# Router matmuls ahead of the expert outputs in the third unit of each step

## The chip, the cores and the metric

The kernel runs on one core of a Trainium2 chip. The metric is the device time of one execution in microseconds (us). Three runs of the kernel before took 1402.08, 1403.19 and 1403.73 us, median 1403.19.

The engines of the core work side by side, each through its own list of instructions in order: TensorE (PE, with its weight loads PEld), VectorE (DVE), ScalarE (ACT), GpSimd (POOL) and SyncE (SP, for transfers). They meet only at semaphores: an instruction raises a semaphore when it is done, and another engine's list stands at a wait until the number is reached.

## The reference

The model is one block on 128 sequences of 32 tokens with 128 features (4096 rows in all): cross attention to a context of 257 tokens, self attention, and four layers of a mixture of experts. The change touches only the last:

```python
def _moe_layer(x, rw, rb, g, b, w1, b1, w2, b2):
    logits = jnp.einsum('bsh,he->bse', x, rw) + rb
    probs = jax.nn.softmax(logits, axis=-1)
    vals, idx = jax.lax.top_k(probs, K)
    vals = vals / vals.sum(axis=-1, keepdims=True)
    mu = x.mean(axis=-1, keepdims=True)
    xc = x - mu
    xhat = xc * jax.lax.rsqrt((xc * xc).mean(axis=-1, keepdims=True) + EPS)
    xe = xhat[None] * g[:, None, None, :] + b[:, None, None, :]
    h = jax.nn.gelu(jnp.einsum('ebsh,ehf->ebsf', xe, w1) + b1[:, None, None, :], approximate=False)
    y = jnp.einsum('ebsf,efh->ebsh', h, w2) + b2[:, None, None, :]
    expert_out = x[None] + y
    comb = jnp.einsum('bsk,bske->bse', vals, jax.nn.one_hot(idx, E, dtype=x.dtype))
    return jnp.einsum('bse,ebsh->bsh', comb, expert_out)
```

There are 4 layers with 4 experts, 512 hidden features, and each row uses its best 2 experts. Every expert is computed for every row, and the weight of those not chosen is zero.

## The kernel before

The rows lie in 8 blocks of 512. A **step** is one block in one layer, so the mixture has 32 steps, numbered 0 to 31. A step has 4 **units**, one per expert e = 0 to 3. The function `unit(u, v, f, third, e, final)` is written once for each engine and says what that engine does in one unit. In it u is the expert worked on now, v the expert before it, f the next step and third the step after next. The four lists stand in the code by hand; no scheduler moves anything.

Values that need more than 16 bits are split in a high and a low half (f16 both), and each product is three matmuls. In one unit:

- PE: `hidden(u)` (L1736), 12 matmuls over 512 columns in 4 chunks, hidden features of u. In unit 1 it then transposes the normalised rows of f into the bank `tbk` (L1766). Then `outputs(v)`: a bias matmul (L1743) and 48 matmuls (L1754) of the expert before. In unit 2 it then does the 12 **router** matmuls for f (L1777) into the bank `lbk`.
- ACT: for each pair of chunks two gelus (gf, L1599) and a copy to the high half (gh, L1604). In unit 1 the high half of the next input (xh, L1609). In unit 3 a Tanh (th, L1612) on what routing left.
- POOL: the low half of the first two chunks, gl = gf - gh (L1586).
- DVE: in unit 0 it normalises f (xc, L1637). In unit 1 it takes moments of third (`deviations`: L1623, L1627, and a Newton iteration, L38 to L53). Then in every unit the low half of the last two chunks (gl, L1649). In unit 1 the low half of f's input, xl = tbk - xh (L1712), which raises the semaphore d_xl. Then `combine(v)` (L1663), four additions of expert v to the rows hs. In unit 2 then `route(f)` (L1673 to L1699), 14 small operations that rank the 4 experts. In unit 3 the weights comb (L1719, L1722).

Waits that matter here: the router matmuls wait for d_xl of f, route waits for them (d_lg), the Tanh waits for the end of route (d_r), combine waits for outputs(v) (d_y), the second half of outputs(v) waits for DVE's low half of v, and outputs(v) waits for the combine of two experts before, since there are two output banks.

In steps 1 to 6 ACT (L1354, L1357) and DVE (L1364, L1368) also make the high and low halves of two experts' weights of later layers per step, at the end of units 0 and 2. Before step 7 PE waits for the last of them.

Of the kernel before, what the change touches and what calls it, by code (L numbers as in the profile page):

```python
# [27 lines left out]
def wait(eng, sem, value):  # L28

    if not isinstance(value, int) or value > 0:  # L30
        eng.wait_ge(sem, value)
# [34 lines left out]
def build(nc, x, ctx, mask, Wq, bq, Wk, bk, Wv, bv, Wo, bo, W_qkv, b_qkv, W_out, b_out,  # L66
# [17 lines left out]
    with ExitStack() as whole:  # L84
# [1385 lines left out]
        with ExitStack() as S:  # L1470
# [98 lines left out]
            with nc.Block() as block:  # L1569
# [46 lines left out]
                def _(dve):  # L1616
                    def deviations(f):

                        base = LNS * f.n
                        mv, rs, rw = mv4[f.m2], rs4[f.m2], rw4[f.m2]  # L1620
                        dve.wait_ge(d_acc, 4 * E * f.n + 4 * E)
                        for k in range(4):
                            dve.bn_stats(st4[:, k, :], hs[:, f.tile(k), :].rearrange("p a c -> p (a c)")).then_inc(d_ln, 1)  # L1623
                        dve.wait_ge(d_ln, base + 4)
                        dve.memset(turn[:, :], 0.0)
                        for k in range(4):
                            dve.bn_aggr(mv[:, k, :], st4[:, k, :]).then_inc(d_ln, 1)  # L1627
                        dve.wait_ge(d_ln, base + 8)
                        inverse_deviation(dve, seed, rs[:, :], rw[:, :], rt4[:, :], mv[:, :, 1], d_ln, base + 8)

                    def normalise(f, final):

                        mv, rs = mv4[f.m2], rs4[f.m2]
                        dve.wait_ge(d_ln, LNS * f.n + LNS)
                        wait(dve, d_xT, f.n)
                        for k in range(4):
                            dve.tensor_scalar(xc[:, k, :], hs[:, f.tile(k), :].rearrange("p a c -> p (a c)"),  # L1637
                                              mv[:, k, 0:1], rs[:, k:k + 1], ALU.subtract, ALU.mult).then_inc(d_x, 1)
                        if final:

                            blk = bass.ds(4 * f.block, 4)
                            dve.wait_ge(d_x, 4 * f.n + 4)
                            dve.tensor_tensor(hs[:, blk, :], hs[:, blk, :], xs[:, blk, :], ALU.add).then_inc(d_sum, 1)

                    def low_half(u):
                        h = FC // 2
                        dve.wait_ge(d_hi, 2 * u.n + 2)
                        wait(dve, d_y, u.n - 1)
                        dve.scalar_tensor_tensor(gl[u.m2][:, h:FC, :], gf[u.m2][:, h:FC, :], 1.0, gh[u.m2][:, h:FC, :],  # L1649
                                                 ALU.mult, ALU.subtract).then_inc(d_loD, 1)  # L1650
# [50 lines left out]
                    def unit(u, v, f, third, e, final):  # L1701
                        if f and e == 0:
                            if not u:
                                deviations(f)
                            normalise(f, final)
                        if third and e == 1:
                            deviations(third)
                        if u:
                            low_half(u)
                        if f and e == 1:  # L1710
                            dve.wait_ge(d_xh, f.n + 1)
                            dve.tensor_tensor(xl[f.m2][:, :], tbk[:, :], xh[f.m2][:, :], ALU.subtract).then_inc(d_xl, 1)  # L1712
                        if v:
                            combine(v, final)
                        if f and e == 2:
                            route(f)
                        if f and e == 3:

                            dve.tensor_scalar(sel2[:, :, :], sel[:, :, :], 0.5 / WS, None, ALU.mult).then_inc(d_comb2, 1)  # L1719
                            dve.wait_ge(d_comb2, f.n + 1)  # L1720
                            dve.wait_ge(d_th, f.n + 1)
                            dve.scalar_tensor_tensor(comb[f.m2][:, :, :], th[:, :, :], 1.0, sel2[:, :, :],  # L1722
                                                     ALU.add, ALU.mult).then_inc(d_comb, 1)
                    steps(dve, unit, low_weights, lead=True)

                @block.tensor
                def _(pe):
                    def hidden(u):

                        if u.e == 0:  # L1730
                            pe.wait_ge(d_xl, u.step.n + 1)
                        x = (xh, xl, xh)
                        for c in range(FC):
                            wait(pe, d_g, FC * (u.n - 1) + c + 1)
                            for k, part in enumerate((0, 0, 1)):
                                last = pe.matmul(hb[c][:, :], w1p[:, u.step.expert(u.e), part, c * P:(c + 1) * P].rearrange("p a f -> p (a f)"),  # L1736
                                                 x[k][u.step.m2][:, :], start=(k == 0), stop=(k == 2))
                            last.then_inc(d_h, 1)

                    def outputs(v):  # L1740
                        wait(pe, d_acc, 4 * v.n + (ACC0 - 4))
                        le = v.step.expert(v.e)
                        pe.matmul(yb[v.m2][:, :], pick[:, le, :].rearrange("p a m -> p (a m)"),  # L1743
                                  b2p[:, :].unsqueeze(1).broadcast_to((P, 4, D)), start=True, stop=False,
                                  skip_group_check=True)
                        for c in range(FC):
                            if c == 0:
                                pe.wait_ge(d_loP, v.n + 1)
                            if c == FC // 2:
                                pe.wait_ge(d_loD, v.n + 1)  # L1750
                            for t in range(4):
                                for k, part in enumerate((0, 1, 0)):
                                    g = (gh, gh, gl)[k][v.m2]
                                    last = pe.matmul(yb[v.m2][:, t * D:(t + 1) * D], g[:, c, t * P:(t + 1) * P],  # L1754
                                                     w2p[:, le, part, c, :].rearrange("p a h -> p (a h)"),
                                                     start=False, stop=(c == FC - 1 and k == 2), skip_group_check=True)
                        last.then_inc(d_y, 1)

                    def unit(u, v, f, third, e, final):
                        if u:  # L1760
                            hidden(u)
                        if f and e == 1:
                            pe.wait_ge(d_x, 4 * f.n + 4)
                            wait(pe, d_xl, f.n)
                            for k in range(4):
                                last = pe.transpose(tbk[:, k * P:(k + 1) * P], xc[:, k, :], ident[:, :])  # L1766
                            last.then_inc(d_xT, 1)
                        if v:
                            outputs(v)
                        if f and e == 2:  # L1770

                            pe.wait_ge(d_xl, f.n + 1)
                            wait(pe, d_r, RSTEPS * f.n)
                            for t in range(4):
                                for k, part in enumerate((0, 1, 0)):
                                    x = (xh, xh, xl)[k][f.m2]
                                    last = pe.matmul(lbk[:, t * E:(t + 1) * E], x[:, t * P:(t + 1) * P],  # L1777
                                                     rwp[:, part, bass.ds(f.layer, 1), :].rearrange("p a e -> p (a e)"),
                                                     start=(k == 0), stop=(k == 2))
                            last.then_inc(d_lg, 1)  # L1780
                    def weights_ready():
                        pe.wait_ge(e_lo1, LE)
                        pe.wait_ge(e_lo2, LE)
                    steps(pe, unit, ready=weights_ready)


# [23 lines left out]
```

## Time and profile before

| | |
|---|---|
| median of 3 runs | 1403.19 us |
| profiled execution, its own time | 1403.19 us |
| its span, first to last instruction | 1401.4 us |
| mean granted PE clock | 0.962 |
| busy, PE / DVE / ACT / POOL | 92% / 87% / 79% / 50% |

The page gives for each engine the time in which it was busy. Idle time of an engine costs nothing if another engine is the one that all wait for. PE's clock has two levels, 1.2 and 2.4 GHz, and the share granted is 0.5 at the lower and 1.00 at the higher. The mixture begins at about 636 us and its main loop at about 640 us; it takes over half of the span. Rows on PE give the time in which a matmul is in the engine, and matmuls overlap: a row of 0.38 us can be followed 0.22 us later by the next. To see how long a part occupies PE, take the distance of two starts.

### The profile page before, as it was taken

What the parts mean: (1) busy time and instruction counts of PE and PEld (TensorE: products, weight loads), DVE (VectorE), ACT (ScalarE), POOL (GpSimd) and SP (SyncE); (2) the same over time, 40 slices, a digit from 0 to 9 for tenths busy, and PEclk for the clock granted to TensorE, in tenths of its full rate; (3) what the DMA queues carried; (4) which work ended last, traced back from release to release, by engine and by line L of the source; (5) the groups of instructions that cost most, each with busy time, mean ns of one, the idle gap of its engine ahead of it and who ended that gap; (6) DMA issues with size and microseconds to landing.
All of it is one profiled execution on the core that took longest, in us unless ns stands there. A gap on an engine that the chain in (4) does not pass through costs nothing.

```text
span 1401.4 us, 45679 instructions
## 1 busy us (share of the span) xinstructions
PE 1292.4 (92%) x15671; PEld 985.1 (70%) x15671; DVE 1215.9 (87%) x3413; ACT 1110.1 (79%) x1877; POOL 706.6 (50%) x557
## 2 busy tenths in 40 slices
PE   5898999999997699976989899999999999999998
PEld 3676777778775588843766667777777777777776
DVE  4799988999998678977999988999999899999985
ACT  3598999999996667645887777888888888888886
POOL 7176777777786845551333333334333333333343
PEclk8899999999998679998999999999999999999999
DMA  5875766767662288800000000000000000000000
GB/s 153 228 212 162 189 184 180 194 181 189 189 180 81 48 218 218 216 1 0 2 1 0 0 1 2 0 0 0 0 0 0 0 0 0 2 8 15 7 17 16
DMA packets 196207, 108.54 MB, mean 77 GB/s; under 512 B 89740, under 2 KB 194028, under 8 KB 196076
## 3 DMA queue, kind: packets, MB, share of 16 engines
q1 hardware_dynamic: 122032, 84.65, 21.7%
q10 hardware_dynamic: 74044, 22.17, 7.2%
q8 instruction: 79, 1.29, 0.4%
q14 instruction: 52, 0.43, 0.1%
HBM read 67.62 MB, written 39.03 MB: 76 GB/s over the span
## 4 chain that ended last, share of the span: by engine, by line
PE 43%; DVE 7%; issue 2%; ACT 1%; DVEq 1%; ACTq 0%
PE pair L1754 20%; PE pair L1736 20%; PE pair L1743 2%; DVE hs L1663 1%; ACT gf L1599 1%; PE pair L1766 1%; PE pair L1777 1%; DVE rt L51 1%; DVE gl L1649 1%; DVE ge L1686 0%; DVE w1p L1364 0%; ACT gh L1604 0%; DVE st L1623 0%; DVE gt L1689 0%; DVE sel L1719 0%
## 5 line engine op out<-in xcount | busy, mean ns | idle before, releaser
L1586 POOL TENSOR_TENSOR gl<-gf,gh 128x1024 f16<-128x1024 f32 x128 | 280.3, 2190 | 492.2 <-ACT gh L1604 492.2
L1599 ACT ACTIVATE gf<-pair,b1c 128x512 f32<-128x512 f32 x512 | 325.9, 679 | 67.7 <-PE pair L1736 65.6
L1754 PE MATMUL pair<-w2p,gh 128*128 (+1 forms) x4096 | 359.7, 220 | 12.0 <-DVE gl L1649 12.0
L1754 PE MATMUL pair<-w2p,gl 128*128 (+1 forms) x2048 | 351.9, 220 | 0.0
L1754 PEld LDWEIGHTS pair<-w2p,gh 128*128 128x128 f16 x4096 | 321.1, 98 | 40.0 <-DVE gl L1649 13.0
L1736 PE MATMUL pair<-xh,w1p 128*128 128x512 f16 x1024 | 328.9, 383 | 5.0 <-DVE w2p L1368 3.5
L404 POOL TENSOR_TENSOR pl<-p,ph 128x1024 f16<-128x1024 f32 x128 | 272.8, 2132 | 119.7 <-ACT ph L461 119.7
L1604 ACT ACTIVATE gh<-gf 128x1024 f16<-128x1024 f32 x256 | 270.6, 1057 | 25.4 <-ACT gf L1599 2.0
L1754 PEld LDWEIGHTS pair<-w2p,gl 128*128 128x128 f16 x2048 | 201.1, 98 | 0.0
L1649 DVE SCALAR_TENSOR_TENSOR gl<-gf,gh 128x1024 f16<-128x1024 f32 x128 | 159.1, 1243 | 45.7 <-ACT gh L1604 35.3
L1736 PE MATMUL pair<-xl,w1p 128*128 128x512 f16 x512 | 195.8, 382 | 0.0
L1736 PEld LDWEIGHTS pair<-xh,w1p 128*128 (+1 forms) x1024 | 100.8, 98 | 114.6 <-issue 8.1
L460 ACT ACTIVATE p<-pair 128x512 f32<-128x512 f32 x256 | 158.2, 618 | 23.5 <-PE pair L866 21.5
L461 ACT ACTIVATE ph<-pair 128x512 f16<-128x512 f32 x256 | 160.7, 628 | 0.0
L768 DVE TENSOR_REDUCE mx<-pair 128x4 f32<-128x1024 f32 x128 | 154.0, 1203 | 1.7 <-PE pair L839 0.7
L1663 DVE SCALAR_TENSOR_TENSOR hs<-pair,comb,hs 128x128 f32 (+1 forms) x512 | 143.2, 342 | 0.9 <-PE pair L1754 0.9
L889 PE MATMUL pair<-VX,ph 128*128 128x36 f16 x1024 | 92.1, 180 | 8.7 <-DVE sl L629 5.9
L889 PEld LDWEIGHTS pair<-VX,ph 128*128 128x128 f16 x1024 | 83.6, 97 | 20.1 <-issue 14.8
L819 PE MATMUL pair<-cT,WkT 128*128 128x512 f32 x128 | 73.9, 660 | 19.1 <-ACT cT L451 11.8
L890 PE MATMUL pair<-VX,ph 128*128 128x36 f16 x1024 | 91.5, 179 | 0.0
L891 PE MATMUL pair<-VX,pl 128*128 128x36 f16 x1024 | 91.4, 179 | 0.0
L1637 DVE TENSOR_SCALAR xc<-hs,mv,rs 128x128 f32 (+1 forms) x128 | 83.4, 713 | 8.2 <-issue 8.0
(237 smaller groups left out, 2505.3 us busy)
## 6 DMA issues: line engine op xcount, KB each, us to landing
KS<-k_parts_dram SPq DMA_DIRECT2D x64, 384.0 KB, 4.6
k_parts_dram<-kh SPq DMA_DIRECT2D x64, 256.0 KB, 2.6
cx<-in_ctx_dram ACTq DMA_DIRECT2D x30, 512.0 KB, 4.5
k_parts_dram<-kl SPq DMA_DIRECT2D x64, 128.0 KB, 2.9
w1p<-in_L_ffn_w_dram SPq DMA_DIRECT2D x8, 512.0 KB, 6.0
w2p<-in_L_ffn_w_dram SPq DMA_DIRECT2D x8, 512.0 KB, 7.2
QS<-q_parts_dram ACTq DMA_DIRECT2D x128, 24.0 KB
Q<-q_parts_dram SPq DMA_DIRECT2D x32, 96.0 KB
```

The costliest lines, as they stand in the source:

```text
L404: pool.tensor_tensor(pl[n % 4][:, :, :], p32[n % 2][:, :, :], ph[n % 4][:, :, :], ALU.subtract).then_inc(pl_done, 1)
L460: act.activation(p32[n % 2][:, c, :], TB[:, c * 512:(c + 1) * 512], ACT.Exp)
L461: act.activation(ph[n % 4][:, c, :], TB[:, c * 512:(c + 1) * 512], ACT.Exp).then_inc(t_read[c], 1)
L768: dve.tensor_reduce(mx[n // PB % 2][:, :, n % PB], RB[:, :].rearrange("p (g k) -> p g k", g=G), AX.X, ALU.max, negate=True).then_inc(r_rea ...
L889: pe.matmul(o, p_hi, hi, start=(c == 0), stop=False)
L1586: pool.tensor_tensor(gl[u.m2][:, 0:h, :], gf[u.m2][:, 0:h, :], gh[u.m2][:, 0:h, :], ALU.subtract).then_inc(d_loP, 1)
L1599: act.activation(gf[u.m2][:, c, :], hb[c][:, :], ACT.Gelu, scale=1.0 / WS, bias=b1c[:, u.step.expert(u.e), c]).then_inc(d_g, 1)
L1604: act.activation(gh[u.m2][:, c - 1:c + 1, :], gf[u.m2][:, c - 1:c + 1, :], ACT.Copy).then_inc(d_hi, 1)
L1649: dve.scalar_tensor_tensor(gl[u.m2][:, h:FC, :], gf[u.m2][:, h:FC, :], 1.0, gh[u.m2][:, h:FC, :], ALU.mult, ALU.subtract).then_inc(d_loD, 1)
L1663: dve.scalar_tensor_tensor(t, yb[v.m2][:, k * D:(k + 1) * D], comb[v.step.m2][:, k, v.e:v.e + 1], t, ALU.mult, ALU.add).then_inc(d_acc, 1)
L1736: last = pe.matmul(hb[c][:, :], w1p[:, u.step.expert(u.e), part, c * P:(c + 1) * P].rearrange("p a f -> p (a f)"), x[k][u.step.m2][:, :], ...
L1754: last = pe.matmul(yb[v.m2][:, t * D:(t + 1) * D], g[:, c, t * P:(t + 1) * P], w2p[:, le, part, c, :].rearrange("p a h -> p (a h)"), start ...
```

## The change

In unit 2 of each step, DVE does `route(f)` before `combine(v)` instead of after it, and PE does the router matmuls before `outputs(v)` instead of after it. No instruction is added, removed or altered, and every wait goes with its instruction.

```diff
@@ -1710,10 +1710,10 @@
                         if f and e == 1:
                             dve.wait_ge(d_xh, f.n + 1)
                             dve.tensor_tensor(xl[f.m2][:, :], tbk[:, :], xh[f.m2][:, :], ALU.subtract).then_inc(d_xl, 1)
+                        if f and e == 2:
+                            route(f)
                         if v:
                             combine(v, final)
-                        if f and e == 2:
-                            route(f)
                         if f and e == 3:
@@ -1765,8 +1765,6 @@
                             for k in range(4):
                                 last = pe.transpose(tbk[:, k * P:(k + 1) * P], xc[:, k, :], ident[:, :])
                             last.then_inc(d_xT, 1)
-                        if v:
-                            outputs(v)
                         if f and e == 2:
 
                             pe.wait_ge(d_xl, f.n + 1)
@@ -1778,6 +1776,8 @@
                                                      rwp[:, part, bass.ds(f.layer, 1), :].rearrange("p a e -> p (a e)"),
                                                      start=(k == 0), stop=(k == 2))
                             last.then_inc(d_lg, 1)
+                        if v:
+                            outputs(v)
```

On PE, in step 0 (the loops' steps read alike, with register instructions between), the difference at the place where unit 2's outputs began is this. L1736 is hidden, L1743 the bias matmul of outputs, rwp the router's weights:

```order
 L1736 MATMUL pair<-xh,w1p 128x512
+L1775 MATMUL pair<-rwp,xh 128x4 x2
+L1775 MATMUL pair<-rwp,xl 128x4
+L1775 MATMUL pair<-rwp,xh 128x4 x2
+L1775 MATMUL pair<-rwp,xl 128x4
+L1775 MATMUL pair<-rwp,xh 128x4 x2
+L1775 MATMUL pair<-rwp,xl 128x4
+L1775 MATMUL pair<-rwp,xh 128x4 x2
+L1775 MATMUL pair<-rwp,xl 128x4
 L1743 MATMUL pair<-b2p,pick 128x512
 L1754 MATMUL pair<-w2p,gh 128x128 x2
```

The router matmuls (L1777 before, L1775 now) stand directly behind hidden and have 49 matmuls of outputs behind them that used to be in front.

On DVE, in unit 2 of the same step, the combine (L1663) goes from in front of the first operation of route to behind its last (L1699):

```order
 L1649 SCALAR_TENSOR_TENSOR gl<-gf,gh 128x1024
-L1663 SCALAR_TENSOR_TENSOR hs<-pair,comb,hs 128x128 x4
 L1673 TENSOR_TENSOR rt_1<-rw_1,rs_1 128x4
 L1674 TENSOR_TENSOR lc<-mv_1,srw 128x16
@@ -1219,4 +1218,5 @@
 L1697 TENSOR_REDUCE top<-sL 128x4
 L1699 SCALAR_TENSOR_TENSOR z<-top,lg 128x16
+L1663 SCALAR_TENSOR_TENSOR hs<-pair,comb,hs 128x128 x4
 L1649 SCALAR_TENSOR_TENSOR gl<-gf,gh 128x1024
```

The low half of the expert (L1649) still comes first, and the low half of unit 3 follows the combine where it followed route.

## Rows read from the trace of the kernel before

**Rows 1.** Windows: us; busy of PE, PEld, DVE, ACT, POOL; PE clock; DMA; GB/s

```profile
655.00:840.00 185.00, 169.00 (x1872) 121.59 (x1870) 169.92 (x474) 149.35 (x213) 66.00 (x29) 0.96 0.00 1
840.00:1395.00 555.00, 555.00 (x6363) 405.42 (x6362) 491.62 (x1468) 462.59 (x635) 212.20 (x98) 1.00 0.01 4
```

**Rows 2.** Waits of PE, 655 to 1395: total us, times, longest

```profile
PE pair L1754 <- DVE gl L1649: 12.0, 6, 4.1
PE pair L1736 <- DVE w2p L1368: 3.5, 1, 3.5
```

**Rows 3.** Chain that ended last, 600 to 1402: start, us, what

```profile
739.00 2.74 PE pair L1754 x24
742.04 3.71 PE pair L1736 x12
...
826.53 4.21 PE pair L1736 x12
```

**Rows 4.** Timeline of PE: start, us, what, [idle before, releaser]

```profile
711.52 0.29 PE L1754 MATMUL pair<-w2p,gh 128*128 128x128 f16 x2 [2.37 <-DVE gl L1649]
...
826.53 0.60 PE L1736 MATMUL pair<-xh,w1p 128*128 128x512 f16 x1 [3.48 <-DVE w2p L1368]
```

**Rows 5.** Timeline of PE, units 1 and 2 of a late step

```profile
1037.61 0.38 PE L1736 MATMUL pair<-xh,w1p 128*128 128x512 f16 x1
...
1043.53 0.38 PE L1736 MATMUL pair<-xh,w1p 128*128 128x512 f16 x1
...
1046.12 0.38 PE L1743 MATMUL pair<-b2p,pick 128*128 128x512 f16 x1
...
1049.02 0.19 PE L1777 MATMUL pair<-rwp,xh 128*128 x2
```

**Rows 6.** Timelines of ACT and POOL in the same step

```profile
1039.99 1.06 ACT L1604 ACTIVATE gh<-gf 128x1024 f16<-128x1024 f32 x1
...
1041.12 2.14 POOL L1586 TENSOR_TENSOR gl<-gf,gh 128x1024 f16<-128x1024 f32 x1 [2.52 <-ACT gh L1604]
```

**Rows 7.** Timeline of DVE in the same step

```profile
1042.35 0.93 DVE L38 SCALAR_TENSOR_TENSOR rw<-mv 128x4 f32<-128x4 f32 x1
...
1045.66 1.23 DVE L1649 SCALAR_TENSOR_TENSOR gl<-gf,gh 128x1024 f16<-128x1024 f32 x1 [0.22 <-DVE rs L53]
1046.81 0.68 DVE L1712 TENSOR_TENSOR xl<-pair,xh 128x512 f16<-128x512 f32 x1
```

**Rows 8.** Timelines of DVE (route and what follows) and POOL

```profile
1028.80 0.15 DVE L1673 TENSOR_TENSOR rt<-rw,rs 128x4 f32<-128x4 f32 x1
...
1030.06 0.23 DVE L1686 TENSOR_TENSOR ge<-ge,lower 128x64 f32<-128x64 f32 x1
1030.32 2.05 DVE L1689 TENSOR_TENSOR gt<-gt,ge 128x64 f32<-128x64 f32 x1
...
1033.47 1.22 DVE L1649 SCALAR_TENSOR_TENSOR gl<-gf,gh 128x1024 f16<-128x1024 f32 x1
...
1030.15 2.14 POOL L1586 TENSOR_TENSOR gl<-gf,gh 128x1024 f16<-128x1024 f32 x1 [3.48 <-ACT gh L1604]
```

**Rows 9.** Timelines of PE and DVE, unit 2 of the step before

```profile
1023.44 0.38 PE L1743 MATMUL pair<-b2p,pick 128*128 128x512 f16 x1
...
1024.59 0.68 DVE L1712 TENSOR_TENSOR xl<-pair,xh 128x512 f16<-128x512 f32 x1
```

**Rows 10.** Timelines of PE and DVE, units 1 and 2 of step 0

```profile
660.15 0.38 PE L1743 MATMUL pair<-b2p,pick 128*128 128x512 f16 x1
...
662.34 0.68 DVE L1712 TENSOR_TENSOR xl<-pair,xh 128x512 f16<-128x512 f32 x1
```

**Rows 11.** Timelines of DVE and PE, preparation of step 0

```profile
644.73 0.69 DVE L1712 TENSOR_TENSOR xl<-pair,xh 128x512 f16<-128x512 f32 x1
...
645.48 0.21 PE L1777 MATMUL pair<-rwp,xh 128*128 128x4 f16 x2 [3.16 <-DVE xl L1712]
```

## Prediction

> **What bounds the kernel now.** I read the windows of busy time first, then TensorE's (PE's) waits, the chain, and last one step in the timelines. The change sits in the mixture-of-experts part, from 640 us on. Two windows split it in two stages [rows 1]: in the 185 us from 655 to 840 PE is busy for 169.00 at a clock of 0.96, in the 555 us after that for all 555.00 at 1.00. So in the late stage the matmuls alone set the time and nothing can be won by an earlier release; the most an edit can win is the loss of the early stage, in which VectorE (DVE) and ScalarE (ACT) also make the low and high weight halves of later layers. That loss is waits and clock. The waits: 12.0 us for DVE's low half (L1649) and 3.5 for its last weight copy [rows 2]. The clock: after the long waits the next matmuls run at half speed. A half of the outputs took 2.74 us instead of 1.34 and the hidden matmuls behind it 3.71, and behind another wait 4.21, instead of 2.59 [rows 3] (2.59 and 1.34 are from an undisturbed step: 1043.53 to 1046.12, and half of 1046.12 to 1049.02 less the 0.22 of the bias matmul [rows 5]). That is 1.4 + 1.1 = 2.5 behind the first and 1.6 behind the other. The clock fell behind a third wait as well, as long as the first (4.1 us); it counts for 2, so 6 us in all. A wait of 2.37 left the clock at full speed, one of 3.48 did not [rows 3, 4]. Together the early stage holds 15.5 + 6 = 21.5 us that could be won.
>
> **The edit on PE.** The 12 router matmuls (L1777) keep their number and their time. They move from behind outputs(v) to ahead of it. They wait for d_xl, and that is the point: in program order DVE makes xl after the moments and Newton steps of the third step (L1623 to L53), after the low half of expert 1 and ahead of combine. Before, 2.90 us of outputs lay between the end of hidden(2) and the router, and covered xl. Now nothing does. In the step at 1040, hidden(2) has issued its last matmul and the bias matmul starts at 1046.12 [rows 5]; xl runs from 1046.81 for 0.68, to 1047.49 [rows 7]. So xl is 1.37 us late for the new place. Hand-over from xl to the router costs 0.06 (xl ended at 645.42, the router began at 645.48 [rows 11]). A new wait of 1.42 us, in which everything behind it on PE stands still: outputs(v), hidden(3), and through them ACT, GpSimd (POOL) and the later DVE work.
>
> Does this wait repeat, or does DVE catch up? I follow what sets xl. PE starts hidden(1) at 1037.61 [rows 5]; ACT follows with gelu and the high half, whose first copy runs 1039.99 to 1041.05 [rows 6]; that releases POOL's low half at 1041.12 for 2.14, to 1043.26 [rows 6]; DVE's L38 had come to its turn at 1042.35 and stood until 1043.28, 0.93 us for an operation on 128x4 [rows 7]; eleven more small steps, the low half at 1045.66 and xl at 1046.81 follow without a pause worth naming. Every link hangs on hidden(1) of the same step, not on how early DVE was before it. Hidden(2) on PE hangs on hidden(1) too, by a fixed run of matmuls. So the gap between them is the same in every step, however late the whole step starts, and PE pays it each time. DVE cannot get out of it by being early: the low half of expert 0 waits for ACT, which waits for hidden(0), and then combine and the moments lead to L38 just as POOL starts.
>
> Steps that pay it: in the late stage the steps 7 to 29, 23 of them (step 30 has no third step to take moments of). Every second step shows a longer gap, as in 1023.44 against 1024.59 + 0.68 = 1025.27, 1.83 [rows 9]; there ACT had been held up by the Tanh, which waits for route. Route now ends earlier, so I take the short gap for all: 23 x 1.42 = **+32.7**. With the long one in every second step the mean is 1.66 and the sum 38; the lower end lets a DVE that is more at ease save 0.3 of the short gap, 1.1 each and 26 in all.
>
> In the early stage 7 steps (0 to 6) pay a wait too. Nothing precedes the first, so its gap can be read: 660.15 against 662.34 + 0.68 = 663.02, 2.87, or 2.93 with the hand-over [rows 10]. In the other six DVE has the two weight copies in two of four units besides. The lower bound is the late stage's 1.42, the upper the first step's 2.93; I take 2.5, nearer the upper since the copies lie ahead of the moments: 7 x 2.5 = **+17.5**, ends 10 and 20.5.
>
> What goes away: the low half of expert 1 stands ahead of xl on DVE, so a PE that has waited for xl can't wait for that low half again; the 12.0 us go. The weight copy (3.5) was late by 3.48 at 826.53 [rows 4]; PE now comes there 2.5 later and DVE 1.8 earlier (next paragraph), so it goes too, and with waits of 2.5 instead of 4.1 the slow clock's 6. **-21.5**.
>
> **The edit on DVE.** Route moves ahead of combine; the counts stay. Route took 1028.80 to 1033.47, 4.67 us, of which 2.05 is one operation on 128x64 whose like took 0.23 just before; POOL began at 1030.15 and ended at 1032.29, just ahead of that operation's end at 1032.37 [rows 8]. In front of combine, route starts 1.03 earlier against ACT's and POOL's work of that unit and its last two-input 128x64 operation ends before POOL starts; 1.8 us per step return to DVE. DVE waits for the router's result inside route: PE delivers it twelve short matmuls after xl, while DVE still has combine(0) and the low half of expert 2 to do, so that wait is nothing. Combine(1) comes up to 2.9 later; outputs(3), which needs its bank, starts some 11 us after the router (two outputs of 2.9, two hidden of 2.6). The 1.8 us would be a gain only where DVE paces the step, in the early stage, and there they are in the 2.5 that I took; in the late stage DVE spends them waiting for ACT. So **0** of their own. The Trainium skill (SBUF — State Buffer, "Who interferes with whom") states that a DVE operation with two inputs in SBUF and a GpSimd one exclude each other, and one with a single SBUF input does not; combine has its other input in PSUM, so by that page the swap puts an immune operation where the exposed ones stood. By it alone one would forecast a gain, the third rival below.
>
> **The sum.** +32.7 + 17.5 - 21.5 = +28.7 on the profiled execution's 1403.19 us (span 1401.4), which is also the median of the runs: 1431.9, say 1432 us. From the ends: 26 + 10 - 21.5 = +14.5 to 38 + 20.5 - 21.5 = +37, so 1418 to 1440.
>
> **Rivals.** (B) The clock. The new waits of the early stage lie between the 2.37 that left it alone and the 3.48 that halved it. If they halve it each time, each costs 1.6 us more (4.21 against 2.59) to 2.5 (2.74 and 3.71 together), 7 of them 11 to 17: 1432 + 14 = 1446. For it speaks the first gap of 2.93; against it that DVE is relieved. In the late stage I exclude nearly the same, as 1.42 is well under 2.37; if it came there too, 23 x 1.6 = 37 more, near 1480. The Trainium skill (TensorE: Matmul & The Clock Gate, "A second HAM failure mode: psum-queue depth-cycling") tells of a kernel in which frequent short idles between groups of matmuls made the clock swing; that page speaks for this last case, no row here does.
> (C) Faster. The mechanism is the port relief: DVE, 1.8 us a step ahead, makes xl 1.4 us earlier and the router finds it ready, in every step; then only the 21.5 go: 1403.2 - 21.5 = 1382. It decides at a gap of 1.42: DVE would have to pass L38 and its followers before POOL's low half of expert 1 starts. Against it: L38 stands blocked until POOL ends and the low half ahead of it waits for ACT [rows 6, 7].
> (D) No change: the late waits shrink to 0.9 or so (23 x 0.9 = 21) while the early stage loses its waits wholly; 1403. Nothing speaks for it but arithmetic.
>
> **Chances.** A, the forecast: 0.80. B: 0.12 (0.10 early only, 0.02 also late). C: 0.05. D: 0.03, of which I count 0.02 as within 0.2% and 0.01 as slower. So slower by over 0.2% (about what a measurement of this kernel can tell from no change) 0.93, within 0.02, faster 0.05. The range for 8 in 10 is A's own 1418 to 1440, stretched to 1447 for B's early case: 1417 to 1447.
>
> **What would show it.** In the late stage PE waits some 23 times for xl at the router's line, 1.4 us each, and in the windows is busy for about 94% where it was 100%; the period from step to step goes from 22.69 us (1023.44 to 1046.12 is one period [rows 5, 9]) to 24.1. In the early stage 7 waits for xl of 2 to 3 us, no wait for L1649, none for L1368, clock at 1.00. Route's two 128x64 operations take 0.23 each and L38 still takes 0.9 or more. I am wrong if PE's wait at the router is under 0.5 us (C), or if the clock is under 1.00 behind these waits (B), or if route still meets POOL.

## The result, and the profile after

The changed kernel took 1441.34 us (median of 4 runs, 1437.91 to 1443.34) against 1402.63 us for the kernel before, beside which it ran. The ratio is 1.0273, with a 95% interval of 1.0249 to 1.0299: 38.7 us slower. The forecast was 1432 us, 1417 to 1447, slower; the time lies in the range, 9 us above the forecast. The profiled execution took 1440.04 us with a span of 1438.2, 36.8 more than the span before.

Where PE waits now, in the view of its waits from 655 us to the end (what waited, for whom, total us, times, longest); it answers to [rows 2]:

```profile
PE pair L1775 <- DVE xl L1712: 46.0, 30, 2.8
```

The waits for the low half and for the weight copy are gone, all of them, and one wait in their place is three times as long in sum. In the windows (us, then busy time of PE, PEld, DVE, ACT, POOL, PE clock) the late stage, which was busy throughout [rows 1], now shows PE at 499.10 of 530 us, and the early stage is no better than it was, clock 0.96 again:

```profile
655.00:840.00 185.00, 171.42 (x1883) 125.47 (x1882) 152.45 (x481) 150.95 (x215) 66.86 (x29) 0.96 0.00 1
850.00:1380.00 530.00, 499.10 (x5657) 360.48 (x5655) 412.50 (x1353) 412.41 (x567) 186.96 (x88) 1.00 0.01 3
```

One late step in the timelines (start, us, engine, what, idle before and its releaser) answers to [rows 5 to 8]. First DVE, then POOL, then PE:

```profile
1041.81 0.23 DVE L1686 TENSOR_TENSOR ge<-ge,lower 128x64 f32<-128x64 f32 x1
1042.06 0.22 DVE L1689 TENSOR_TENSOR gt<-gt,ge 128x64 f32<-128x64 f32 x1
...
1056.18 1.66 DVE L38 SCALAR_TENSOR_TENSOR rw<-mv 128x4 f32<-128x4 f32 x1
...
1060.22 1.22 DVE L1649 SCALAR_TENSOR_TENSOR gl<-gf,gh 128x1024 f16<-128x1024 f32 x1 [0.22 <-DVE rs L53]
1061.36 0.68 DVE L1712 TENSOR_TENSOR xl<-pair,xh 128x512 f16<-128x512 f32 x1
...
1044.71 2.13 POOL L1586 TENSOR_TENSOR gl<-gf,gh 128x1024 f16<-128x1024 f32 x1 [5.45 <-ACT gh L1604]
1055.68 2.14 POOL L1586 TENSOR_TENSOR gl<-gf,gh 128x1024 f16<-128x1024 f32 x1 [3.14 <-ACT gh L1604]
...
1060.46 0.38 PE L1736 MATMUL pair<-xh,w1p 128*128 128x512 f16 x1
1062.33 0.30 PE L1775 MATMUL pair<-rwp,xh 128*128 x2 [1.49 <-DVE xl L1712]
...
1062.74 0.38 PE L1743 MATMUL pair<-b2p,pick 128*128 128x512 f16 x1
```

Route's two operations on 128x64 take 0.23 and 0.22 us; the one that stood 2.05 us behind POOL [rows 8] is over long before POOL starts at 1044.71. L38 now comes to its turn earlier and stands 1.66 us, until POOL is done at 1057.82. DVE has won 1.8 us and stands 0.7 of it off right there. So xl ends at 1062.04. The last matmul of hidden(2) starts at 1060.46, and the next one could have started 0.22 later, at 1060.68. For that xl is 1.36 us late, and the router starts 0.29 behind xl, at 1062.33: a delay of 1.65. The profile calls 1.49 of it idle, since it counts from the end of that last matmul (1060.84), which a next one would have overlapped by 0.16.

The steps add up as follows. I split at the place where hidden(2) of step 7 has issued and a next matmul can start: 841.98 before, and 842.06 - 1.48 - 0.16 = 840.42 after (the router of that step starts at 842.06 behind an idle time of 1.48). What preceded the mixture made the main loop start 0.41 later. The early stage is thus 2.0 us shorter than before, and from there to the end it is 597.8 against 559.4, 38.4 us longer.

### The profile page after: what moved, and what is told of

Its sections match the earlier page's. It is cut to its first block, busy times and chain, and to the rows that moved or that the text cites. A ratio compares the mean times of both kernels' runs of the same rounds, so it can differ in the third digit from the quotient of the medians.

```text
span 1438.2 us, 45679 instructions
## 1 busy us (share of the span) xinstructions
PE 1298.9 (90%) x15671; PEld 988.7 (69%) x15671; DVE 1156.3 (80%) x3413; ACT 1109.5 (77%) x1877; POOL 704.6 (49%) x557
## 4 chain that ended last, share of the span: by engine, by line
PE 21%; DVE 17%; issue 10%; ACT 5%; DVEq 2%; ACTq 0%
PE pair L1754 11%; PE pair L1736 9%; DVE hs L1663 3%; ACT gf L1599 3%; DVE rw L38 2%; ACT gh L1604 2%; DVE st L1623 2%; DVE xl L1712 1%; DVE xc L1637 1%; DVE rs L53 1%; DVE rt L49 1%; DVE rt L51 1%; PE pair L1775 1%; PE pair L1743 1%; DVE gl L1649 1%
## 5 line engine op out<-in xcount | busy, mean ns | idle before, releaser
L1736 PE MATMUL pair<-xh,w1p 128*128 128x512 f16 x1024 | 326.8, 380 | 1.2 <-ACT gf L1599 1.2
L1649 DVE SCALAR_TENSOR_TENSOR gl<-gf,gh 128x1024 f16<-128x1024 f32 x128 | 158.0, 1234 | 140.5 <-ACT gh L1604 132.2
L1736 PE MATMUL pair<-xl,w1p 128*128 128x512 f16 x512 | 194.8, 380 | 0.0
L1736 PEld LDWEIGHTS pair<-xh,w1p 128*128 (+1 forms) x1024 | 100.5, 98 | 109.0 <-ACT gf L1599 2.7
L1663 DVE SCALAR_TENSOR_TENSOR hs<-pair,comb,hs 128x128 f32 (+1 forms) x512 | 143.3, 342 | 1.7 <-PE pair L1754 1.3
L819 PE MATMUL pair<-cT,WkT 128*128 128x512 f32 x128 | 72.7, 650 | 18.3 <-ACT cT L451 11.2
L866 PE MATMUL pair<-QS,KS 98*128 98x128 f16 x1024 | 83.5, 225 | 3.3 <-ACT ph L461 2.9
```

What stands on the lines that cost most here:

```text
L1663: dve.scalar_tensor_tensor(t, yb[v.m2][:, k * D:(k + 1) * D], comb[v.step.m2][:, k, v.e:v.e + 1], t, ALU.mult, ALU.add).then_inc(d_acc, 1)
```

## The experiments

Times of all kernels are given as the ratio to the kernel before, run beside it, and its 95% interval.

**PE's half alone.**

```diff
-                        if f and e == 2:
-                            route(f)
                         if v:
                             combine(v, final)
+                        if f and e == 2:
+                            route(f)
```

(on DVE; PE as in the changed kernel)

> Only PE's half of the change: the router matmuls ahead of outputs(v), DVE still combine before route. Theory 1 (the cost is PE's wait for xl): all of the late stage's cost is here. Some 23 waits at the router of 1.48 us, or up to 1.9 in every second step if the Tanh still holds ACT up, and about 0.3 us a step for the router restarting; late stage +38 to +44 us. In the early stage route is still blocked by POOL, so the waits are longer than in the changed kernel. Total 1440 to 1465 us. Theory 2 (the cost comes from DVE, combine held up behind route): about 1403 us, no waits at the router.

Measured: 1456.47 us, ratio 1.0371 (1.0327 to 1.0414). The router of a late step in PE's timeline:

```profile
1057.26 0.33 PE L1775 MATMUL pair<-rwp,xh 128*128 x2 [1.48 <-DVE xl L1712]
```

The late stage is the same as in the changed kernel: 23 waits, 32.4 us, of 1.48 or 1.49 with a period of 24.45 to 24.49 in steps 7 to 22, and of 0.97 to 1.34 after that. So its whole cost is PE's half, and DVE's relief of 1.8 us a step changes nothing there, in either direction. The difference of 15 us is the early stage, with seven waits at the router of up to 6.2 and 24.6 in sum, another of 2.5 for the last weight copy, and a clock of 0.93 against 0.96. The longer wait in every second step, which the expectation left open for a Tanh that still holds ACT up, did not come: xl is 1.36 us late in each of steps 7 to 22 here too.

**DVE's half alone.** The reverse: DVE as in the changed kernel, PE as before.

```diff
+                        if f and e == 2:
+                            route(f)
                         if v:
                             combine(v, final)
-                        if f and e == 2:
-                            route(f)
```

> Only DVE's half: route before combine, PE as before (router behind outputs). Theory 1: the late stage has no wait of PE and its period stays at 22.69 us; route's 128x64 operations take 0.23 us each, so DVE has 1.8 us more idle time a step; only the early stage can move the time, by the 21.5 us it loses at most; 1385 to 1412 us. Theory 2: near the changed kernel, 1435 to 1445 us.

Measured: 1400.24 us, ratio 0.9994 (0.9976 to 1.0012), no change. The late period is 22.68 us as before. In the early stage PE still waits 11.2 us for the low half (before 12.0) and 3.4 for the weight copy. DVE was given 1.8 us a step, and the stage in which PE waits for it did not get shorter. The last experiment bears on why.

**xl ahead of the low half.** In the changed kernel, unit 1 on DVE:

```diff
+                        if f and e == 1:
+                            dve.wait_ge(d_xh, f.n + 1)
+                            dve.tensor_tensor(xl[f.m2][:, :], tbk[:, :], xh[f.m2][:, :], ALU.subtract).then_inc(d_xl, 1)
                         if u:
                             low_half(u)
-                        if f and e == 1:
-                            dve.wait_ge(d_xh, f.n + 1)
-                            dve.tensor_tensor(xl[f.m2][:, :], tbk[:, :], xh[f.m2][:, :], ALU.subtract).then_inc(d_xl, 1)
```

> The changed kernel, and in unit 1 DVE makes xl ahead of the low half instead of behind it, so xl is ready 1.15 us earlier. Theory 1: the wait at the router in the late stage falls from 1.48 to about 0.33 us (23 x 1.15 = 26 us back), period about 23.2; total 1408 to 1422 us. Rival (PE would wait anyway at this place, for the low half next, or for the chain behind POOL's block of L38): the time stays above 1430 us, with waits for the low half L1649 instead.

Measured: 1396.86 us, ratio 0.9957 (0.9939 to 0.9976). A swap of two neighbours on DVE takes back the whole loss and 6 us more. A late xl and its router in the timelines of DVE and PE:

```profile
1037.88 0.69 DVE L1710 TENSOR_TENSOR xl<-pair,xh 128x512 f16<-128x512 f32 x1
...
1038.85 0.30 PE L1775 MATMUL pair<-rwp,xh 128*128 x2 [0.17 <-issue]
```

0.17 us are left, which the profile puts down to issue. But the router starts 0.28 behind xl's end (1038.57) here too, in each of steps 7 to 22: xl is only 0.05 late, and the rest of the delay of 0.33 (0.17 and 0.16 of overlap) is the hand-over from DVE to PE. The period is 23.15. The total is 11 us under my bracket, and what I had not counted is the early stage: its waits for xl are 0.85 us (the first 1.6), none for the low half, 1.7 for the weight copy, and the clock stays at 1.00.

**The router between the halves of outputs.** In the changed kernel, on PE: `router` holds the 12 matmuls with their waits and is handed to `outputs(v, between)`.

```diff
                             if c == FC // 2:
+                                if between:
+                                    between()
                                 pe.wait_ge(d_loD, v.n + 1)
```

> The changed kernel with the router matmuls between the two halves of outputs(v) instead of ahead of it: bias and 24 matmuls, 1.56 us, stand between hidden and the router. Theory 1: that covers the 1.48 us, so no wait at the router in the late stage, its period 22.69 us, router 0.28 us instead of 0.55; in the early stage short waits; total 1390 to 1410 us. Rival (what costs is that router and xl are coupled in the same unit at all, or route before combine): above 1425 us.

Measured: 1389.53 us, ratio 0.9908 (0.9879 to 0.9937). Taken again:

> The same kernel as with the router between the halves, taken again beside the last one, to hold its gain: 0.8 to 1.0% under the kernel before by theory 1; under 0.5% if the first was luck.

1390.63 us, ratio 0.9902 (0.9876 to 0.9928). It is the best version found, 12 us under the kernel before and at the lower end of my bracket. From the chain that ended last, unit 2 of a late step (start, us, what), and the xl of that step in DVE's timeline:

```profile
1054.30 0.22 PE pair L1743
1054.52 1.34 PE pair L1756 x24
1055.86 0.48 PE pair L1776 x12
1056.34 1.36 PE pair L1756 x24
...
1054.82 0.68 DVE L1712 TENSOR_TENSOR xl<-pair,xh 128x512 f16<-128x512 f32 x1
```

Bias and 24 matmuls, 1.56 us, stand between hidden and router, and the profile shows no wait. The period in steps 7 to 22 is 22.88 all the same, not the 22.69 that I expected. Xl ends at 1055.50 and the router's first matmul starts at 1055.79, again some 0.29 behind it: the cover is 0.1 short of xl's lateness and the hand-over, 1.36 + 0.28. And the router takes 0.48 in the chain, not 0.28 (see the fixed address below). In steps 23 to 29, where the addresses are fixed, the period is 22.68 and the router takes 0.28. The early stage shows 7 waits for xl of 1.2, 0.3 and five of 0.6, one of 1.7 for the weight copy, clock 1.00, and periods of 23.46 where before short ones of 22.7 to 23.1 and long ones of 28.5 to 29.8 took turns.

**Middle place and xl first together.** Both edits above.

> Router between the halves of outputs(v), route before combine, and xl made ahead of the low half in unit 1. Theory 1 (PE waits only for what is late): the early stage's 7 waits for xl (4.5 us in the run with the router in the middle) go, but the low half of expert 1 is now last and is needed at the same place, so PE waits for that instead, some 0.3 us less each; 1385 to 1390 us, late stage unchanged at 22.88. Rival: xl first frees the early stage wholly, 1380 to 1385 us.

Measured: 1401.45 us, ratio 1.0005 (0.999 to 1.002). Both theories missed. The late stage is at 22.68, but in the early stage the periods take turns at 22.7 and 28.5, the clock falls again (0.96), and PE waits as follows (view of waits):

```profile
PE pair L1776 <- DVE xl L1710: 8.7, 3, 3.3
PE pair L1736 <- DVE w2p L1368: 3.4, 1, 3.4
PE pair L1756 <- DVE gl L1649: 2.5, 4, 0.7
```

**Middle place without DVE's swap.** PE as in the version with the router in the middle, combine ahead of route.

> Router between the halves of outputs(v), DVE as in the kernel before (combine ahead of route). Tells what of the 12 us gained with the router in the middle belongs to DVE's swap. Theory 1: late stage 22.7 to 22.9 as there; early stage has route blocked by POOL again (1.8 us more a step), so waits for xl of 1 to 4 us and a fallen clock; 1400 to 1415 us. Rival (the place of the router alone made the gain): 1388 to 1393 us.

Measured: 1407.76 us, ratio 1.0034 (1.002 to 1.0048). The place of the router alone made no gain. DVE's swap, worth nothing with the router at the end, is worth 17 to 18 us with the router in the middle. Nearly all of it is early stage (late, four waits of 0.3 to 0.4 and a period 0.2 longer in every second step): two early waits are 4.80, and the early clock is 0.95.

**The moments behind xl.** In the changed kernel, DVE, unit 1:

```diff
-                        if third and e == 1:
-                            deviations(third)
                         if u:
                             low_half(u)
                         if f and e == 1:
                             dve.wait_ge(d_xh, f.n + 1)
                             dve.tensor_tensor(xl[f.m2][:, :], tbk[:, :], xh[f.m2][:, :], ALU.subtract).then_inc(d_xl, 1)
+                        if third and e == 1:
+                            deviations(third)
```

> The changed kernel with the moments and Newton steps of the third step behind xl in unit 1 instead of ahead of the low half. Tests what makes xl late. Theory 1 (the chain POOL's low half, L38 blocked, 11 small steps, low half, xl): the low half waits only for ACT and xl ends about 1 us before hidden(2) has issued; no wait at the router in the late stage; the moments now fall in unit 2, where the Newton steps can meet POOL and make the low half of expert 2 later; total 1390 to 1415 us. Rival (xl is late because of ACT's xh or the transposes): waits at the router stay over 1 us each and the time over 1430 us.

Measured: 1452.73 us, ratio 1.036 (1.0336 to 1.0384). Of the waits theory 1 was right: no wait at the router in the late stage. Of the time it was wrong, 38 us above its bracket, as the wait moved. In DVE's and PE's timelines:

```profile
1045.19 1.99 DVE L51 SCALAR_TENSOR_TENSOR rt<-rt,rw 128x4 f32<-128x4 f32 x1
...
1057.19 0.39 PE L1743 MATMUL pair<-b2p,pick 128*128 128x512 f16 x1 [1.25 <-DVE hs L1663]
```

The moments, with a Newton step that stands 1.99 us behind POOL, are now ahead of combine, and the bias matmul of the expert two further waits for combine to free its bank: 33.3 us in 34 waits of the late stage. So what stands ahead of xl makes it late, and put elsewhere the same work made combine late.

**POOL out of L38's way.** In the changed kernel, POOL's low half of unit 1 also waits for xl.

```diff
                             pool.wait_ge(d_hi, 2 * u.n + 1)
+                            if f and e == 1:
+                                pool.wait_ge(d_xl, f.n + 1)
```

> The changed kernel, and in unit 1 POOL's low half also waits for xl, so nothing of POOL stands in the way of L38 there. Tests the link in my chain: xl is late since L38 stands until POOL ends. Theory 1: L38 takes 0.16 us in the late stage instead of 1.66, xl ends 1.5 us earlier, so no wait or under 0.2 us at the router; but POOL's half of expert 1 now comes 2.1 us after xl, so PE waits about 1.3 us for it at the outputs instead; period 24 to 24.8, total 1430 to 1450 us. Rival (L38's block is not what sets xl): waits at the router of over 1 us stay, with those for POOL on top, and the total is over 1455 us.

Measured: 1477.69 us, ratio 1.0526 (1.0494 to 1.0558). DVE and PE in a late step:

```profile
1099.40 0.16 DVE L38 SCALAR_TENSOR_TENSOR rw<-mv 128x4 f32<-128x4 f32 x1
...
1103.09 0.68 DVE L1714 TENSOR_TENSOR xl<-pair,xh 128x512 f16<-128x512 f32 x1
...
1104.06 0.33 PE L1777 MATMUL pair<-rwp,xh 128*128 x2 [0.35 <-DVE xl L1714]
```

L38 takes 0.16 instead of 1.66, and the late waits at the router fall from 32.4 us in 23 steps to 6.2 in 13, 0.35 in most of them. The link holds. The total was 28 us over theory 1's bracket and in the rival's, whose waits of over 1 us at the router did not come but for one of 1.01. PE waits for POOL 31.1 us in the late stage (24 waits, 1.3 each, as expected). Beside that POOL works off two halves back to back, 4.22 us, most second late periods are 26.4 (against 24.4), and the clock in 850 to 1380 is 0.97 where all other versions had 1.00. I had priced neither.

**A fixed address for the router's weights.** In the changed kernel; it uses layer 0's router weights in all layers.

```diff
-                                                     rwp[:, part, bass.ds(f.layer, 1), :].rearrange("p a e -> p (a e)"),
+                                                     rwp[:, part, 0:1, :].rearrange("p a e -> p (a e)"),
```

> The changed kernel with layer 0's router weights used in all layers, at a fixed address, which leaves two instructions that set addresses out of the router's matmuls in every looped step. The results differ, the work is the same. Theory 3 (the router restarts slowly because these instructions are no longer hidden behind queued matmuls): in steps 7 to 22 the 12 router matmuls take 0.45 us or less instead of 0.55 and the wait shrinks by 0.1 or so; period 24.2 instead of 24.48, total 3 to 5 us less than the changed kernel, 1435 to 1438 us. Rival (the 0.55 comes from weight loads that can't run ahead of a wait): 0.55 and 24.48 stay.

Measured: 1436.12 us, ratio 1.0243 (1.0219 to 1.0268). The intervals of the two totals overlap, so the chains decide. The changed kernel's chain first, unit 2 of a late step:

```profile
891.01 0.55 PE pair L1775 x12
891.56 0.24 PE pair L1743
```

The chain of this kernel at the same place of a late step:

```profile
1058.82 0.45 PE pair L1775 x12
1059.28 0.24 PE pair L1743
```

0.45 instead of 0.55, wait 1.33 instead of 1.48, period 24.21 instead of 24.48: 0.27 us a step in the 16 steps 7 to 22. By the starts in the timelines, the hand-over from xl to the router falls from 0.28 to 0.13, and the time from the router's first start to the next matmul's from 0.41 to 0.44 (1062.33 to 1062.74 above) to 0.31 (1058.82 to 1059.14). In the kernel before, which sets the addresses too, it was 0.30, from 1049.02 [rows 5] to the next hidden matmul:

```profile
1049.32 0.38 PE L1736 MATMUL pair<-xh,w1p 128*128 128x512 f16 x1
```

So the two address instructions of a step cost 0.27 us where the router starts as soon as xl is done, and nothing where 48 matmuls are queued ahead. That the chain still has 0.45 here and 0.28 in the kernel before is no slower router: behind a wait the chain counts from the router's first start, behind other matmuls from the end of the last of them, which the router overlaps.

**Three quarters.** As with the router in the middle, but behind chunk 3 of 4 of outputs.

```diff
                             if c == FC // 2:
-                                if between:
-                                    between()
                                 pe.wait_ge(d_loD, v.n + 1)
+                            if c == 3 and between:
+                                between()
```

> Route before combine, router behind three quarters of outputs(v) instead of half. Cover 2.2 us instead of 1.56. Theory 1 (a wait is only what the cover leaves): the early stage's waits for xl of 0.6 us go and the late stage stays at 22.7 to 22.9; 1384 to 1390 us. Rival (the small wait at the router keeps PE behind DVE, and without it the waits for the low half of expert 1 come back with the fallen clock, as with the router at the end): 1395 to 1402 us.

Measured: 1400.83 us, ratio 0.9986 (0.9968 to 1.0004). The rival was right: no wait for xl at all, but waits for the low half again (0.6, 2.4, 3.7 and 3.7) with a fallen clock, late period 22.68, and the gain is lost. It and the middle version differ in the early stage in who comes first, DVE or POOL, where operations of the two exclude each other. DVE's weight copy and POOL's low half, first here:

```profile
731.82 2.25 DVE L1364 SCALAR_TENSOR_TENSOR w1p<-w1p,gain  x1
...
731.38 2.14 POOL L1586 TENSOR_TENSOR gl<-gf,gh 128x1024 f16<-128x1024 f32 x1 [3.60 <-ACT gh L1604]
...
741.54 0.29 PE L1756 MATMUL pair<-w2p,gh 128*128 128x128 f16 x2 [3.74 <-DVE gl L1649]
```

and in the middle version:

```profile
724.23 0.74 DVE L1364 SCALAR_TENSOR_TENSOR w1p<-w1p,gain  x1
...
724.90 2.67 POOL L1586 TENSOR_TENSOR gl<-gf,gh 128x1024 f16<-128x1024 f32 x1 [3.61 <-ACT gh L1604]
...
755.38 0.20 PE L1776 MATMUL pair<-rwp,xh 128*128 128x4 f16 x2 [0.61 <-DVE xl L1712]
```

In the first POOL starts 0.44 us ahead of the copy, and DVE stands 1.5 us in it. In the second the copy is 0.67 ahead, and POOL, which has time, is the one that stands. With the 0.6 us that PE waits at the router in each step the order is the same in every step: this copy is ahead of POOL, by 0.6 to 0.7 from the second on, while at the other copy of the step POOL is 1.0 ahead and DVE stands some 0.95 us. Without the small wait the order changes from step to step, DVE stands longer in one, and PE waits 3.7 us for its low half in the next, with an early clock of 0.95. The kernel with xl ahead of the low half is regular too: a wait of 0.85 in each early step, all periods 23.70, clock 1.00. That the small wait makes the order regular, and the order the gain, is read from these rows and was not tried by itself; the shorter waits and the clock, which stays up behind them, come together in all versions, so their shares are open.

## Why the prediction was right, and where it was off

- **Where the new wait is and how long.** The place and xl's lateness were right: forecast 1.37 us, measured 1.36 in each of steps 7 to 22 and 1.26 or 1.36 in steps 23 to 28, and the shorter gap stands in every step, as chosen. The Trainium skill (SBUF — State Buffer, "Who interferes with whom") says that a DVE operation with two inputs in SBUF and a GpSimd one exclude each other, so that the later stands until the first is done; L38's 1.66 us until POOL's end, and POOL's 2.67 behind the weight copy in the version with the router in the middle, agree.
- **The hand-over from xl to the router.** Too small, and this is the first missed term. The 0.06 was read in the preparation of step 0 [rows 11]; in steps 7 to 22 it is 0.28, and 0.13 in steps 23 to 28. The delay is so 1.65 a step and not 1.42, and over the 23 steps 36.1 us against the forecast 32.7. That the profile shows 23 waits with 32.4 us, close to 32.7, is luck: its idle times leave out the 0.16 of overlap that each wait also costs.
- **That it repeats and DVE can't catch up.** Right, and shown from both sides: with DVE relieved and without, the wait is 1.48; with POOL out of L38's way, or xl one place earlier, most or all of it goes.
- **The router keeps its time.** Wrong, and this is the second missed term. From its first start to the next matmul's it takes 0.41 to 0.44 us in steps 7 to 22, not 0.30, which makes 1.9 us. With the hand-over the period is 24.48 there instead of the 24.1 forecast, which only steps 23 to 28 show. The fixed address takes 0.27 a step of both back, 4.3 us in 16 steps. The late stage lengthened by 38.4: 36.1 of delay, 1.9 of router, and 0.4 that was not taken apart.
- **The early stage's new waits.** Over-sized: 7 x 2.5 = 17.5 was the term. The idle times are 2.79, 1.85, 1.54, 2.17, 1.54, 2.16 and 1.53, 13.6 in all, or 14.7 with 0.16 of overlap each.
- **The early stage's clock.** Wrong, and this is the third missed term. I let the clock stay full behind waits of 2.5. It fell behind those of 2.79, 1.85, 2.17 and 2.16, where the 48 matmuls of outputs took 3.85 us in the first and 4.31 in the other three (rows below) instead of 2.68, some 6 us in all. A clock under 1.00 was one of the signs that I had named for being wrong. Of the rival B its early case came true in 4 of 7 steps; its late case did not: behind 23 waits of 0.96 to 1.49 us the clock is 1.00. For that case spoke the Trainium skill (TensorE: Matmul & The Clock Gate, "A second HAM failure mode: psum-queue depth-cycling"), which tells of another kernel whose clock swung with frequent short idles; the changed kernel's late stage does not show it.
- **What goes away.** Right in kind: not one wait for the low half or the weight copy is left. The early stage as a whole was forecast to shorten by 4.0 (21.5 - 17.5) and shortened by 2.0. Its new costs are 14.7 of delay and 6 of clock, so 22.7 must have gone where I had counted 21.5. Two short waits of the kernel before, which I had left out, are 0.5 of that (the row below, from its view of waits); the rest was not taken apart.
- **DVE's relief costs and gains nothing of its own.** Right for the changed kernel's late stage. In the early stage it is worth 15 us there (1456 against 1441), which I had inside the 2.5 of a wait. Rival C, the port relief as a gain, was wrong as told, with the router ahead of outputs; with the router in the middle the relief decides between 5 us lost and 12 gained.

```profile
PE pair L1766 <- DVE xc L1637: 0.5, 2, 0.3
```

The sum in the trace's terms is 38.4 - 2.0 + 0.4 = 36.8, against 28.7. The forecast's own range without the clock, 1418 to 1440, does not hold the measured 1441.34; the part that I had added for rival B does. The time came as near as it did because the early waits, taken too long by 2.8, made up for part of the clock.

The chain of the changed kernel in three early steps, the outputs (start, us, what) behind waits of 1.85, 2.17 and 2.16:

```profile
690.33 4.31 PE pair L1754 x48
...
741.37 4.31 PE pair L1754 x48
...
792.40 4.31 PE pair L1754 x48
```

## What to carry to other kernels

Ahead of moving an instruction that waits, read when its input is ready against when its new place comes up: here the matmuls in front of the router were its cover, 2.9 us of them for an input that is 1.4 us late and handed over in another 0.3. DVE's relief by 1.8 us a step could not replace them, because input and place both hang on the same earlier event. Look for the middle: half of the cover took away all but 0.2 us a step of the late stage's cost. And where operations of two engines exclude each other, less waiting is not always less time; test the place of a wait, not only its absence.

## What the runs showed that I had not expected

- A stage with a wait of 0.6 us in each step was faster than the same stage without it. With it each early step from the third on takes 23.46 us; without it 22.68 and 28.3 to 29.0 take turns.
- The length of a wait alone doesn't tell whether the clock falls. It fell behind one of 1.85 us (changed kernel, 689.63) and not behind one of 2.37 in the kernel before [rows 4]. Single late waits of 1.48 left it at 1.00. With POOL out of L38's way it is 0.50 in 1056.42 to 1059.82, behind two idle times of 0.35 and 1.24 whose ends lie 2.05 us apart (1053.20 and 1055.25). What decides between them stays open; nothing here was made to test it.
- The instructions that set addresses are free behind a queue of matmuls and cost where the matmuls start as soon as their input is ready: 0.27 us a step for two of them, of which 0.15 is a later first start and 0.12 a longer run of the twelve. Even behind 24 matmuls, with no wait in the profile, they cost 0.2 of it.
